# Two chained transformer layers on one core: another order of the work ahead of the first attention unit

## The edit

The first keys and queries are loaded as soon as each block is stored, rather than after all five projections. Query block 0 is projected behind key block 0. Four more staging buffers for the split parts are laid into the buffer of the exponentials, used by the first ten jobs only. The modulation weights leave that buffer for the feed-forward and cross-attention weight buffers; they are loaded once the first eight key quarters are in, and MV and MG, the other weights and the context, and the query projections 1 to 3 come behind, while the first "S" no longer waits for them. The ones beside the keys are written by a DMA from a small row in place of a GpSimd memset of 3x16384, and VectorE's wait for the bias columns and rows ahead of everything is moved to the pieces that use them.

```diff
+N_SPARE = 4
+N_FIRST = 10
     def first(self):
+        self.put("CONST")
         t = self.norm(0, 0)
+        for v in range(2):
+            self.at(0, lambda v=v: self.load_q(v))
+            for kb in range(UNITS[v].NKB):
+                self.at(0, lambda v=v, kb=kb: self.after(lambda: v == 0 or len(self.k_in) >= UNITS[0].NKB, lambda: self.load_k(v, kb)))
+        self.at(0, lambda: self.after(lambda: len(self.k_in) == N_QUARTERS, lambda: self.load_q(2)))
         for b in range(NBLK):
             t_h = yield t, ("TR", 0, b), 0
             if b < NBLK - 1:
                 t = self.norm(0, b + 1)
             yield from self.project(t_h, 0, "k", b)
-        yield from self.project(t_h, 0, "q", 0)
-        self.put("CONST")
-        self.on_pool(self.pe, 18)
-        for v in range(2):
-            self.at(self.pe, lambda v=v: self.load_q(v))
-            for kb in range(UNITS[v].NKB):
-                self.at(self.pe, lambda v=v, kb=kb: self.load_k(v, kb))
-        self.at(self.pe, lambda: self.load_q(2))
-        self.at(self.pe + 6, lambda: self.put("LOAD", "others"))
+            if b == 0:
+                yield from self.project(t_h, 0, "q", 0)
         for i in range(S // P // 2):
             yield from self.values(t_h, 0, i)
-        t = yield self.pe + 5, ("MV",), 0
+        t = self.pe
+        while len(self.k_in) < N_QUARTERS or t + 25 > self.pe:
+            if len(self.k_in) < N_QUARTERS:
+                t = self.pe
+            elif "MODULATION" not in self.marks:
+                self.marks.add("MODULATION")
+                self.put("LOAD", "modulation")
+            yield self.pe + 1, None, 0
+        yield self.pe, ("MV",), 0
         for k in range(3):
-            yield t, ("MG", k), 0
-        self.modulated = True
+            yield self.pe, ("MG", k), 0
+        self.put("LOAD", "others")
         for b in range(1, NBLK):
             yield from self.project(t_h, 0, "q", b)
...
-            if u.n not in self.laid or not self.modulated:
+            if u.n not in self.laid:
...
-            if piece[0] == "QK" and piece[-1] == 0 and self.unstored:
-                continue
+            if piece and piece[0] == "QK" and piece[-1] == 0:
+                if self.unstored >= (1 if self.projections >= N_FIRST // KC else 3):
+                    continue
...
+        vec_w = ff[:, 0:KC * 6 * D].rearrange("p (c n) -> p c n", c=KC)
+        gate_w = wcq[:, :, :].rearrange("p c (k n) -> p c k n", k=3)
+        silr = wco[:, :, :].rearrange("p c (h n) -> p c h n", h=2)
...
+        def place(n):
+
+            if n < N_FIRST:
+                return n % (N_PARTS + N_SPARE), n // (N_PARTS + N_SPARE)
+            i = (n - N_FIRST) % N_PARTS
+            return i, (n - N_FIRST) // N_PARTS + (N_FIRST - 1 - i) // (N_PARTS + N_SPARE) + 1
...
         def _(eng):
-            ada = chunked(w["ada"])
             eng.dma_start(wq[:, :, :], chunked(w["in_proj"])).then_inc(s_ld["wq"], 16)
-            for k, v in enumerate((2, 5, 8)):
-                eng.dma_start(vec_w[:, :, 2 * k * D:2 * (k + 1) * D], ada[:, :, (v - 2) * D:v * D]).then_inc(s_ld["ada"], 16)
-                eng.dma_start(gate_w[:, :, k, :], ada[:, :, v * D:(v + 1) * D]).then_inc(s_ld["ada"], 16)
+            eng.wait_ge(s_ones, 1)
+            eng.dma_start(K[KQ:KQ + KM, :, :, :].rearrange("p a h t -> p (a h) t"),
+                          mrow[0:KM, :].rearrange("p (a t) -> p a t", a=1).to_broadcast([KM, N_QUARTERS * HG, BLK])).then_inc(s_key_ones, 16)
...
         def _(eng):
+            eng.memset(mrow[0:KM, :], 1.0).then_inc(s_ones, 1)
             eng.memset(ps[:, 4, :], 0.0).then_inc(s_clear, 1)
-            eng.wait_ge(s_ld["cols"], 16)
-            eng.wait_ge(s_ld["rows"], 16)
...
-                    eng.memset(K[KQ:KQ + KM, :, :, :], 1.0).then_inc(s_const, 1)
```

More of the change, by code:

```diff
@@ L118, in __init__ @@
         self.table = "exp"
-        self.modulated = False
-        self.unstored = self.packs = self.spreads = self.divides = self.projected = 0
+        self.marks = set()
+        self.unstored = self.projections = self.packs = self.spreads = self.divides = self.projected = 0
         self.blocks, self.block = [], None
@@ L250, in project @@
         self.unstored += 1
+        self.projections += 1
         self.at(t, lambda: self.split(a, which, b))
@@ L399, in next_dense @@
         for chain in self.chains:
+            if id(chain) not in self.pending:
+                continue
             t, piece, early = self.pending[id(chain)]
-            if self.open and piece[:len(self.open)] != self.open:
+            if self.open and (not piece or piece[:len(self.open)] != self.open):
                 continue
-            if piece[0] == "QK" and piece[-1] == 0 and self.unstored:
-                continue
-            ring = self.s_out[-2] if piece[0] in ("FLIP", "TR", "QK", "FC1") else self.r_out[-3]
+            if piece and piece[0] == "QK" and piece[-1] == 0:
+                if self.unstored >= (1 if self.projections >= N_FIRST // KC else 3):
+                    continue
+            ring = 0 if not piece else self.s_out[-2] if piece[0] in ("FLIP", "TR", "QK", "FC1") else self.r_out[-3]
             if not self.open:
@@ L455, in dense @@
     def dense(self, t, piece, chain):
+        if not piece:
+            self.pending.pop(id(chain))
+            self.at(max(t, self.pe), lambda: self.advance(chain, None))
+            return
         kind = piece[0]
@@ L598, in build, with part_of, all_parts @@
         ff2 = ff[:, KC * F:KC * F + FC * D].rearrange("p (f n) -> p f n", f=FC)
+        vec_w = ff[:, 0:KC * 6 * D].rearrange("p (c n) -> p c n", c=KC)
+        gate_w = wcq[:, :, :].rearrange("p c (k n) -> p c k n", k=3)
+        silr = wco[:, :, :].rearrange("p c (h n) -> p c h n", h=2)
         spare = E[:, :, :, :].rearrange("p e h n -> p (e h n)")
-        vec_w = spare[:, 0:KC * 6 * D].rearrange("p (c n) -> p c n", c=KC)
-        gate_w = spare[:, KC * 6 * D:KC * 9 * D].rearrange("p (c k n) -> p c k n", c=KC, k=3)
-        silr = spare[:, KC * 9 * D:KC * 9 * D + KC * 2 * P].rearrange("p (c h n) -> p c h n", c=KC, h=2)
-        def rest(n):
-            i = 2 * (n % N_PARTS)
-            return hid[:, i:i + 2, :].rearrange("p a n -> p (a n)")
+        spare_rest = spare[:, 0:N_SPARE * BLK].rearrange("p (i n) -> p i n", i=N_SPARE)
+        spare_parts = E[:, 1:3, :, :].rearrange("p e h n -> p (e h n)")[:, 0:N_SPARE * 3 * BLK // 2].bitcast(BF16)\
+            .rearrange("p (i r n) -> p i r n", i=N_SPARE, r=3)
+        def place(n):
[3 more added lines that the diff above has]
+            return i, (n - N_FIRST) // N_PARTS + (N_FIRST - 1 - i) // (N_PARTS + N_SPARE) + 1
+        def rest(n):
+            i = place(n)[0]
+            return spare_rest[:, i - N_PARTS, :] if i >= N_PARTS else hid[:, 2 * i:2 * i + 2, :].rearrange("p a n -> p (a n)")
+        def part_of(n, r, nt):
+            i = place(n)[0]
+            return spare_parts[:, i - N_PARTS, r, 0:nt] if i >= N_PARTS else parts[:, i, r, 0:nt]
+        def all_parts(n, nt):
+            i = place(n)[0]
+            return spare_parts[:, i - N_PARTS, :, 0:nt] if i >= N_PARTS else parts[:, i, :, 0:nt]
         gy_out, gy_mlp = hid[:, FC - 2:FC, :], h[:, 0:2, :]
@@ L615, in build @@
                                                 "ff", "wq2", "wo2", "wcq2", "wco2", "ff2")}
-        s_const, s_ones, s_power = sem("constants_made"), sem("ones_beside_values"), sem("power_made")
-        s_clear = sem("accumulator_cleared")
+        s_const, s_ones, s_power = sem("constants_made"), sem("ones_made"), sem("power_made")
+        s_clear, s_value_ones, s_key_ones = sem("accumulator_cleared"), sem("ones_beside_values"), sem("ones_beside_keys")
         s_silu, s_silr, s_mod, s_gb = sem("silu_done"), sem("silu_spread"), sem("modulation_done"), sem("gated_bias_done")
@@ L626, in build @@
         s_r1, s_p2, s_p3 = sem("rest_done"), sem("part2_done"), sem("part3_done")
-        s_stored = [sem(f"parts_stored{i}") for i in range(N_PARTS)]
+        s_stored = [sem(f"parts_stored{i}") for i in range(N_PARTS + N_SPARE)]
         s_stat, s_var, s_rstd, s_h = sem("bn_stats_done"), sem("variance_done"), sem("rstd_done"), sem("normed")
@@ L664, in stored @@
         def stored(n):
-            return s_stored[n % N_PARTS], 16 * (n // N_PARTS + 1)
+            i, before = place(n)
+            return s_stored[i], 16 * (before + 1)
         def scores_end(v, s):
@@ L678, in build @@
         LOADED = 16 * len(Q_PARTS)
-        CONST = 6
+        CONST = 5
         def sbank(n):
@@ L745, in _ @@
                             eng.wait_ge(s_const, CONST)
+                            eng.wait_ge(s_key_ones, 16)
                         eng.wait_ge(s_laid, 16 * (v + 1))
@@ L780, in _ @@
                         if u.g == 0:
-                            eng.wait_ge(s_ones, 2 * (1 + u.a % 2))
+                            eng.wait_ge(s_value_ones, 1 + u.a % 2)
```

(41 more changed lines are left out.)

## The computation

```python
# x: 2048 x 256, ctx: 1601 x 256, 16 heads of 16 features
def _attend(q, k, v):
    scores = einsum('bhqd,bhkd->bhqk', heads(q), heads(k)) / sqrt(DK)
    return softmax(scores, axis=-1) @ heads(v)
# first layer
x = x + out_proj(_attend(*split(layernorm(x) @ in_proj)))      # 2048 queries, 2048 keys
x = x + co(_attend(cq(layernorm(x)), ck(ctx), cv(ctx)))         # 1601 keys
x = x + ff2(gelu(ff1(layernorm(x))))
# second layer: c = the first two rows of ctx, one for each half of x
sh, sc, gate (three of each) = split(silu(c) @ ada_w + ada_b)
# each half: modulated norm, self-attention over its 1024 rows, gate
# then attention of each half to the other's keys, gate; then the gated MLP
```

## Where the time went without the edit

| | |
|---|---|
| measured, median of 3 | 2796.93 us (2792.24 to 2798.17) |
| profiled execution | 2792.2 us, span 2790.4 us |
| TensorE busy | 2629.9 us, 94% |
| VectorE busy | 2004.3 us, 72% |
| ScalarE busy | 1692.1 us, 61% |
| GpSimd busy | 388.0 us, 14% |
| store of a staged part, issue to landing | 2.9 us |
| load of a key or query slice, issue to landing | 2.3 us |

### Its profile

The page is one execution under the profiler, slowest core; times in us unless marked ns, Lnnn a source line. Parts: engine busy times, 40 slices in busy tenths (PEclk is TensorE's granted clock), DMA queues, the critical chain, the costliest instruction groups (busy, mean ns, idle before and its releaser), DMA issues. The chain is left out here.

```text
span 2790.4 us, 38418 instructions
## 1 busy us (share of the span) xinstructions
PE 2629.9 (94%) x14012; PEld 990.2 (35%) x14012; DVE 2004.3 (72%) x3485; ACT 1692.1 (61%) x1905; POOL 388.0 (14%) x578
## 2 busy tenths in 40 slices
PE   4799999999999999999999999999999999999995
PEld 2423232232232232353353343443333333444344
DVE  3697788888888778857857766767778778675821
ACT  2045666666666666666666666666666656666661
POOL 2200101010010010011202111212121121101201
PEclk9789999999999999999999999999999999999998
DMA  4511311112112122112212112222222222111100
GB/s 139 156 40 33 112 47 50 53 42 57 51 40 60 44 55 63 44 38 61 48 30 63 46 34 69 54 79 70 68 70 59 73 62 68 52 46 50 36 16 12
DMA packets 192506, 159.94 MB, mean 57 GB/s; under 512 B 55744, under 2 KB 181184, under 8 KB 192320
## 3 DMA queue, kind: packets, MB, share of 16 engines
q1 hardware_dynamic: 189456, 153.57, 20.2%
q10 hardware_dynamic: 2864, 3.93, 0.4%
HBM read 120.57 MB, written 27.10 MB: 53 GB/s over the span
## 5 line engine op out<-in xcount | busy, mean ns | idle before, releaser
L993 DVE TENSOR_REDUCE mx<-ps 128x1 f32<-128x512 f32 (+1 forms) x2880 | 1793.7, 678 | 454.8 <-PE ps L765 449.6
L915 ACT ACTIVATE E<-ps 128x1024 f32<-128x1024 f32 (+1 forms) x1440 | 1424.9, 1024 | 727.0 <-PE ps L751 707.7
L765 PE MATMUL ps<-K,Q 96*128 96x512 bf16 (+1 forms) x3072 | 942.8, 370 | 14.9 <-DVE mx L993 9.6
L751 PE MATMUL ps<-Q,K 99*128 99x512 bf16 (+1 forms) x2880 | 866.5, 383 | 38.7 <-ACT hid L959 25.1
L784 PE MATMUL ps<-E,V 128*17 128x512 f32 (+1 forms) x5760 | 761.6, 601 | 34.1 <-ACT E L915 29.5
L765 PEld LDWEIGHTS ps<-K,Q 96*128 96x128 bf16 x3072 | 285.1, 97 | 639.8 <-DVE mx L993 333.3
L751 PEld LDWEIGHTS ps<-Q,K 99*128 99x128 bf16 (+1 forms) x2880 | 236.6, 98 | 655.1 <-ACT E L915 360.7
L784 PEld LDWEIGHTS ps<-E,V 128*17 128x17 f32 (+1 forms) x5760 | 96.1, 95 | 269.0 <-ACT E L915 181.2
L1167 POOL CAST mp<-nm 128x16 bf16<-128x16 f32 x64 | 16.3, 255 | 1090.7 <-DVE nm L1000 1090.7
L957 ACT ACTIVATE parts<-ps,cols 128x512 bf16<-128x512 f32 (+1 forms) x64 | 43.3, 676 | 164.9 <-PE ps L816 161.3
L1186 POOL TENSOR_TENSOR parts<-hid,parts 128x512 bf16<-128x512 f32 (+1 forms) x64 | 74.4, 1182 | 368.1 <-DVE parts L1041 368.1
(11 more groups left out here) (81 smaller groups left out, 1041.1 us busy)
## 6 DMA issues: line engine op xcount, KB each, us to landing
K<-k_parts SPq DMA_DIRECT2D x1056, 64.0 KB, 2.2
Q<-q_parts SPq DMA_DIRECT2D x384, 64.0 KB, 2.3
q_parts<-parts SPq DMA_DIRECT2D x32, 384.0 KB, 2.9
k_parts<-parts SPq DMA_DIRECT2D x30, 384.0 KB, 2.9
aT<-O SPq DMA_DIRECT2D x256, 32.0 KB
inverse<-inverses SPq DMA_DIRECT2D x64, 128.0 KB
xs<-in_x SPq DMA_DIRECT2D x4, 512.0 KB, 11.7
ff<-in_ff SPq DMA_DIRECT2D x2, 1024.0 KB, 7.0
```

What stands on the lines that cost most here:

```text
L751: last = eng.matmul(ps[0:u.KW[s], sbank(n) + i, :], K[0:KQ + KM, slot, hd, at:at + u.KW[s]], Q[0:KQ + KM, v % N_QUERIES, hd, :], start=Tru ...
L765: last = eng.matmul(ps[:, rbank(n), i * u.KBW[kb]:(i + 1) * u.KBW[kb]], Q[0:KQ, v % N_QUERIES, hd, qt * P:(qt + 1) * P], K[0:KQ, qn % N_QU ...
L915: eng.activation(E[0:u.KW[s], gs % N_EXP, 2 * p:2 * p + 2, :], ps[0:u.KW[s], sbank(n):sbank(n) + 2, :], ACT.Exp, scale=SCALE).then_inc(s_s ...
L993: eng.tensor_reduce(to, of, AX.X, ALU.max).then_inc(s_rfree, 1)
```

## Measured

New time over old: 0.9916, so faster.

The changed kernel takes 2771.9 us (median, 2770.55 to 2773.01), the kernel before 2795.66 us in the same comparison: ratio 0.9916, 95% interval 0.9898 to 0.9933. That is 24 us less (0.8%); 42 were forecast, and the time lies inside the forecast range.

The account below looks back on a forecast made before the run. TensorE was taken as the limit once scores begin, after a prologue of chained waits. First exponential 69 us sooner, less 25 us of moved work, nets 44; less 2 for sync-queue waits, 2,755 us, range 2,738 to 2,776.

Parts of the forecast that it names:

- early start: Prologue: without the wait for the bias rows, VectorE starts near 7 or 8 us, 12 us sooner.
- The lead of the first exponential: End of the prologue: first search near 41 us, not 110.5; first exponential near 98 us, 69 us sooner.
- The search stretch: First unit's 64 searches: about 41 us of VectorE, plus some 10 for values, splits and norms, ending near 92 us.
- The work given back: Stage bounded by TensorE: modulation, 6.2 + 8.0 us, and three query projections, 11 us, move in; 25 us lost.
- the forecast's 44 us: Whole kernel: net gain of 44 us, from 69 us of lead less 25 us given back, before 2 us off.
- The 0.45 us per query matmul: Three moved query projections: 24 matmuls of perhaps 0.45 us each at full clock, 11 us of TensorE.
- The strongest counter-case: Prologue: searches wait for all stores, keys delayed; lead only 20 us, under the 25 given back; 2,802 us; slower 0.02.

## Afterwards

### Why the prediction was right in direction and inside its range, and where it missed

**Main cause.** The changed kernel is 24 us faster (ratio 0.9916, interval 0.9898 to 0.9933) because its first exponential comes 61.7 us earlier, at 105.5 us instead of 167.2, while TensorE work moved behind it lengthens the rest by 40.0 us, from 2623.2 to 2663.2. The runs bear out this sum:

| kernel | first search | first exponential | rest of the span | ratio |
|---|---|---|---|---|
| before | 110.5 | 167.2 | 2623.2 | 1 |
| before, without VectorE's wait for the bias rows and GpSimd's memset beside the keys | 97.4 | 154.2 | 2626.6 | 0.9955 |
| that, and the store and loads of the queries issued ahead of the key loads; gate rows late | 100.7 | 163.3 | 2623.8 | 0.9985 |
| that, with the gate rows first of all | 80.8 | 147.2 | 2626.9 | 0.9930 |
| changed, with the wait for the bias rows put back | 61.1 | 116.2 | 2664.2 | 0.9953 |
| changed | 49.6 | 105.5 | 2663.2 | 0.9916 |
| changed, first layer's values left out | 49.3 | 102.0 | 2658.6 | 0.9877 |

Kernels with nothing moved have a rest of 2623 to 2627 us; those with the new order and all its work have 2663 to 2664, however early they begin.

**Two parts of the gain.** The wait of VectorE for the bias rows, taken out of the kernel before alone, gave 13 us (2780.9 against 2793.9); put back alone into the changed kernel it cost 10 us. The new order without the early start gave 12 us (2780.3 against 2792.6), although it brought the first exponential 51 us forward (167.2 to 116.2): 41 of those went back.

**The early start: right.** The forecast had VectorE start 12 us sooner; it was 20.1 to 7.7 us, and everything behind it followed. The reason given in part, that the modulation weights left the first traffic, was not needed: with them still in it VectorE started at 7.4 us.

**The lead of the first exponential: right in kind, 69 us forecast, 61.7 measured.** The first search was put at 41 us and came at 49.6, since TensorE's list has the last key block's transposes and projection ahead of it. The search stretch itself was shorter than forecast, 49.6 to 90.3 us instead of 41 to 92; the forecast had values and norms in it, and neither lay there. The values came behind it: the first one stood behind 14 searches of the next unit, and the first score waited for it, so that last search to first exponential took 15 us instead of 6.

**The work given back: the step that failed.** The forecast counted modulation and three query projections, 25 us (they took 12.2 and 11.6), and put the value projections into the search stretch, where VectorE is the limit. The planner takes a ready search ahead of a ready projection, unless it reckons VectorE to be too far behind, and in a stretch of searches the searches kept coming first, so all eight value projections came at its end: one ahead of the first exponential, seven (13.3 us of TensorE) in the first unit. That unit took 60.1 us instead of 50.1. Moved work was 37.0 us, not 25, and the loss 40.0. A loss of 40.0 us instead of 25 and a lead of 61.7 us instead of 69 are the difference between the forecast's 44 us and the 21.7 us by which the span fell. The two errors pointed the same way; the time is still inside the range because the range was wide on that side. The 0.45 us per query matmul was a guess rather than a reading (the rows before have 0.711 us on average, over a mix of clocks); 0.48 us was measured.

**Not one for one.** The values are the missing term by busy time, but not its full price. With them all but left out of the changed kernel (about 17 us of TensorE) the span fell by 8.1 us and the ratio by 0.0039, 11 us: the first exponential came 3.5 us earlier, and only 4.6 of the 13.3 us behind it came back. In the first unit TensorE's weight loads then waited for VectorE's searches more often (9.0 us instead of 3.9), in a list still laid out for the values; in the second the granted clock was lower (0.94 instead of 0.96), and that unit took 1.6 us longer. Both are seen in the traces, and neither was tested as the cause. So TensorE's busy time alone does not give the price of moved work here, as the prediction had it. How the 40 us divide among values, queries, modulation and the clock stays open: only the values were tried.

**The strongest counter-case** (searches start only once all stores are through, and the first exponential comes only 20 us sooner) **did not occur,** but something like it was at work in the kernel before. The sync engine issues in the order of its list, so there the query store, ready near 83 us, was issued at 93.96 behind 48 key loads and ten weight loads, and the query loads started only at 105.6:

```profile
65.85 22.81 SPq L1193 DMA_DIRECT2D K<-k_parts  x48
...
93.96 4.87 SPq L1233 DMA_DIRECT2D q_parts<-parts  x2
105.62 8.62 SPq L1193 DMA_DIRECT2D Q<-q_parts  x18
```

With the queries put ahead of the keys and the gate rows ahead of both (and without VectorE's wait for the bias rows and the memset), the first search came at 80.8 us and the kernel took 2773.1 us, which cannot be told from the whole change (0.9930 against 0.9916, intervals overlap), with no work moved and no spare buffers.

Between the last issue of the store and the first query load the sync engine of the kernel before stood 6.8 us waiting for the store to land. That such a wait is made on the issuing engine agrees with the Trainium skill, "DMA: Bandwidth & Descriptors", section "Anatomy of one DMA — SWDGE (gpsimd) path": a semaphore wait happens on the issuing sequencer before dispatch.

### What to carry to other kernels

Take as the gain of a faster prologue the lead at the first instruction of the stage that fills the limiting engine, less the work that now lies behind that point, and read from the planner's priority rule, not from its source order, where each piece falls. The busy time of that work is only a first estimate of its price: of 13.3 us left out here, 4.6 came back. A stall on an engine is worth something only if what it holds back is what ends last: the most visible stall here (two casts of 11.6 us) was worth nothing as long as the query store was held back, while issuing that store and its loads ahead of the keys brought the first exponential 7 us forward (154.2 to 147.2). When DMA issues are reordered, look at which engine's list waits for each of them: with the gate rows loaded late, VectorE stood 29.7 us, and the gain of the reordering was gone.

### What the runs showed of the hardware

GpSimd's memset of 3x16384 bfloat16 took 13.75 us, and next to it two VectorE casts of 128x512 that otherwise take 0.76 us took 11.61:

```profile
66.79 13.75 POOL L1114 MEMSET K<- 3x16384 bf16 x1
...
69.54 11.61 DVE L1041 CAST parts<-hid 128x512 bf16<-128x512 f32 x2
```

The Trainium skill, "GPSIMD Engine Reference", section "Key points", says that the two engines share their SBUF interfaces and that they contend when VectorE runs in a two-port mode or has two inputs in SBUF. The trace agrees that they contend; in which mode the casts ran, no run shows. With a DMA in place of the memset the casts took 0.76 us, and the time stayed as it was (2782.1 against 2780.9 us).

While only searches ran, from 57 to 92 us of the changed kernel, TensorE was granted 0.50 of its clock (1.2 GHz), though its busy time reads 34.45 of 35 us; each search took VectorE 0.60 us, and TensorE kept up: of these 35 us its weight loads stood 26.7 waiting for VectorE's searches. The first value projection, at that clock, took 3.75 us; later ones, at 1.00, took 1.9 (7 in 13.30). Stages of the changed kernel around the first exponential (105.5 us), columns as above:

```profile
57.00:92.00 35.00, 34.45 (x59) 6.05 (x58) 34.97 (x60) 0.00 (x0) 2.42 (x7) 0.50 0.33 91
...
104.00:106.00 2.00, 2.00 (x7) 0.73 (x6) 0.84 (x2) 0.50 (x1) 0.00 (x0) 0.55 0.00 0
106.00:110.00 4.00, 3.96 (x22) 1.10 (x20) 3.84 (x7) 2.94 (x4) 0.00 (x0) 1.00 0.00 0
...
172.00:180.00 8.00, 8.00 (x31) 3.49 (x31) 3.30 (x8) 2.05 (x2) 0.00 (x0) 0.66 0.07 15
```

So the busy share in the first of these rows does not mean that TensorE is at its limit. The clock fell again, to 0.66, from 172 to 180 us, behind the modulation's matmuls of two columns (48 in 6.33 us from 166.4), which in this kernel lie in a stage where TensorE's time counts. In the kernel before it stood at 0.68 from 96 to 104 us, behind the same matmuls. That they are the cause was not tested, and it also fell, to 0.87, from 294 to 307 us of the changed kernel, where there are none.
